# Gate products of a mixture of experts in four column groups of float32, behind the first up product

**Trace summary.** One profiled execution on the slowest core, in us unless ns is written; L12 is line 12 of the kernel. 1 busy time (PEld: TensorE's weight loads), 2 busy tenths in 40 slices (PEclk: granted clock), 3 DMA queues, 4 the chain that ended last, 5 costly groups with the idle time before them and its releaser, 6 DMA issues.

```text
span 1477.0 us, 18738 instructions
## 1 busy us (share of the span) xinstructions
PE 1397.8 (95%) x6856; PEld 1127.8 (76%) x6856; DVE 868.4 (59%) x1938; ACT 537.9 (36%) x1185; POOL 182.1 (12%) x200
## 2 busy tenths in 40 slices
PE   7889989988998869999999999999999999999997
PEld 5667867876876657888888888888888888888885
DVE  5666576576667659755456545547454555544655
ACT  2783585287279235323122113213123212212321
POOL 2322131132122125500000000000000000000000
PEclk9999989999999979999999999999999999999999
DMA  7613740770382044300011100010200101100100
GB/s 262 188 36 108 228 108 30 219 195 23 113 249 58 1 130 129 101 29 29 15 58 58 43 0 11 33 57 1 89 12 1 37 9 56 65 37 1 34 10 28
DMA packets 50988, 106.75 MB, mean 72 GB/s; under 512 B 6049, under 2 KB 11937, under 8 KB 49233
## 3 DMA queue, kind: packets, MB, share of 16 engines
q1 hardware_dynamic: 50896, 105.56, 23.5%
HBM read 73.99 MB, written 31.56 MB: 71 GB/s over the span
## 4 chain that ended last, share of the span: by engine, by line
PE 62%; DVE 1%; ACT 0%; DMA 0%; issue 0%; SPq 0%; POOLq 0%; POOL 0%; DVEq 0%
PE acc L1343 24%; PE ring L1272 24%; PE ring L1332 12%; PE ring L1296 1%; PE ring L1319 1%; PE acc L1389 1%; PE acc L1362 0%; DMA stage<-in_Wsu 0%; PE ring L1414 0%; DVE stats L1543 0%; DVE stage L1539 0%; DVE h_lo L1484 0%; DVE g_lo L1503 0%; DVE h L1497 0%; SPq L1128 0%
## 5 line engine op out<-in xcount | busy, mean ns | idle before, releaser
L1245 ACT ACTIVATE ring<-ring,b_sw 128x512 f32<-128x512 f32 x128 | 84.7, 662 | 386.1 <-PE ring L1332 386.0
L1497 DVE TENSOR_TENSOR h<-h,ring 128x512 f32<-128x512 f32 x128 | 87.5, 684 | 215.8 <-ACT ring L1245 215.8
L1272 PE MATMUL ring<-x_parts_hi,w_up_hi 128*128 128x512 f32 x512 | 201.6, 394 | 1.5 <-DVE w_up_lo L1455 1.1
L1272 PE MATMUL ring<-x_parts_lo,w_up_hi 128*128 128x512 f32 x512 | 200.4, 391 | 0.0
L1272 PE MATMUL ring<-x_parts_hi,w_up_lo 128*128 128x512 f32 x512 | 199.6, 390 | 0.0
L1231 ACT ACTIVATE h<-ring,b_up 128x512 f32<-128x512 f32 x128 | 88.3, 690 | 216.2 <-PE ring L1272 199.2
L475 ACT ACTIVATE a_probs<-a_probs,a_ntop 128x512 f32<-128x512 f32 (+3 forms) x256 | 140.6, 552 | 29.1 <-DVE a_ntop L812 25.4
L808 DVE CUSTOM_DVE_ANT_0 a_probs<-a_s,a_dist 128x512 f32<-128x512 f32 (+3 forms) x256 | 110.2, 486 | 59.8 <-PE a_s L662 58.7
L1483 DVE CAST h_hi<-h 128x512 fp32r<-128x512 f32 x128 | 54.5, 426 | 128.2 <-ACT h L1231 128.2
L1272 PEld LDWEIGHTS ring<-x_parts_hi,w_up_hi 128*128 128x128 f32 x512 | 96.3, 188 | 23.5 <-DVE w_up_lo L1455 1.8
L1272 PEld LDWEIGHTS ring<-x_parts_hi,w_up_lo 128*128 128x128 f32 x512 | 96.4, 188 | 20.6
(11 more groups left out here) (213 smaller groups left out, 2711.7 us busy)
## 6 DMA issues: line engine op xcount, KB each, us to landing
qk_parts<-a_nat SPq DMA_DIRECT2D x32, 512.0 KB, 3.0
a_stack_q<-qk_parts SPq DMA_DIRECT2D x48, 256.0 KB, 5.1
a_stack_k<-qk_parts SPq DMA_DIRECT2D x48, 256.0 KB, 6.5
wb<-expert_weights SPq DMA_DIRECT2D x48, 256.0 KB, 3.4
a_probs_t<-in_xt SPq DMA_DIRECT2D x4, 1024.0 KB, 5.0
a_x<-in_x SPq DMA_DIRECT2D x4, 1024.0 KB, 8.4
x_rows<-a_x SPq DMA_DIRECT2D x16, 256.0 KB, 6.2
stage<-x_rows SPq DMA_DIRECT2D x16, 256.0 KB, 4.7
```

The lines of the kernel that those rows point to most:

```text
L1245: act.activation(z[:], z[:], ACT.Silu, bias=b_sw[:, sw_of(u), m:m + 1]).then_inc(s_silu, 1)
L1272: mm = pe.matmul(bank(c, (f"h{m}", u))[:], w_up[a][:, u, k, m * P:(m + 1) * P], xt[b][:, k, :], start=(k == 0 and n == 0), stop=(k == KT - ...
L1497: dve.tensor_tensor(h[:, m, :], h[:, m, :], bank(c, (f"z{m}", u))[:], ALU.mult).then_inc(s_zread, 1)
```

**Starting point.**

- time, median of 3 runs: 1479.13 us (1477.08 to 1479.23)
- profiled execution: 1478.71 us, its span 1477.0 us
- mean granted TensorE clock: 0.98
- busy share of the span: PE 95%, DVE 59%, ACT 36%, POOL 12%

**Task.**

```python
for j in range(C):                       # C = 2
    gate = xt @ Wg[j] + bg[j]            # 512 -> 8 logits per token
    _, ids = jax.lax.top_k(gate, K)      # K = 6 of 8
    in_top = jax.nn.one_hot(ids, NE, dtype=gate.dtype).sum(-2) > 0
    w = jax.nn.softmax(jnp.where(in_top, gate, -jnp.inf), axis=-1)
    h = jnp.einsum('th,nhe->nte', xt, Wup) + bup[:, None, :]
    h = jax.nn.silu(jnp.einsum('nte,nef->ntf', h, Wsw) + bsw[:, None, :]) * h
    eo = jnp.einsum('nte,neh->nth', h, Wdn) + bdn[:, None, :]
    out = jnp.einsum('nth,tn->th', eo, w[:, :N])
    ...
    xt = res + out
```

**Modification.** The gate's weight tile holds plain float32 weights, 32 columns per k tile (8 used, the rest zero), and lies behind the identity in SBUF, no longer ahead of `rows`; the 960 bytes per partition that it took there are gone, so the tiles from `rows` to `ident` move down by as much. The gate products of a step run behind the first up product instead of between its parts. Each writes 32 rows of the bank: k tile k goes to rows 32k to 32k + 31, so four products lie in four column groups of TensorE, and two rounds (x hi, x lo) are added up there. The four k tiles are summed by the turning products, whose matrix now has 128 rows. ScalarE copies 128 rows instead of 16, behind its first copy of h. In the order of the ring, gate and the first h change places.

```diff
--- before.py
+++ after.py
@@ -942,6 +942,7 @@
     PIECE = 512
     STAGES = TT
     WB = 3
+    GW = P // KT
     LASTU = UNITS - 1
     ctx = ExitStack()
     with ctx:
@@ -954,7 +955,6 @@
         w_up = [sb(f"w_up_{s}", [P, UNITS, KT, E], F32R) for s in ("hi", "lo")]
         w_sw = [sb(f"w_sw_{s}", [P, 1 + N, ET, E], F32R) for s in ("hi", "lo")]
         w_dn = [sb(f"w_dn_{s}", [P, UNITS, ET, H], F32R) for s in ("hi", "lo")]
-        w_gate = sb("w_gate", [P, KT * C * 16 + 112], F32R)
         rows = sb("rows", [P, H], F32R)
         wt = sb("wt", [P, S], F32R)
         wb = sb("wb", [P, WB, S])
@@ -963,10 +963,10 @@
         gp = [sb(f"g_{s}", [P, ET, S], F32R) for s in ("hi", "lo")]
         stage = sb("stage", [P, STAGES, PIECE])
         ident = sb("ident", [P, P], F32R)
-        row_space = sb("row_space", [64, S])
-        gate_t = row_space[0:16, :]
-        w_rows = row_space[32:64, :]
-        fold = sb("fold", [16, 8])
+        w_gate = sb("w_gate", [P, KT * C * GW])
+        gate_t = sb("gate_t", [P, S])
+        w_rows = sb("w_rows", [32, S])[:]
+        fold = sb("fold", [P, 8])
         b_up = sb("b_up", [P, UNITS, ET])
         b_sw = sb("b_sw", [P, 1 + N, ET])
         b_gate = sb("b_gate", [P, C, NE])
@@ -989,7 +989,7 @@
         acc = [ctx.enter_context(nc.psum_tensor(f"acc{m}", [P, S], F32)) for m in range(KT)]
         ring = [ctx.enter_context(nc.psum_tensor(f"ring{m}", [P, S], F32)) for m in range(4)]
 
-        ORDER = [("gate", 0), ("h0", 0), ("h1", 0), ("h0", 1), ("z0", 0), ("z1", 0), ("h1", 1), ("z0", 1), ("z1", 1)]
+        ORDER = [("h0", 0), ("gate", 0), ("h1", 0), ("h0", 1), ("z0", 0), ("z1", 0), ("h1", 1), ("z0", 1), ("z1", 1)]
         for u in range(2, UNITS):
             ORDER += [("h0", u), *((("wt", u),) if u == SH else ()), ("h1", u), ("z0", u), ("z1", u)]
         SLOT = {key: n for n, key in enumerate(ORDER)}
@@ -1182,13 +1182,13 @@
 
             scratch = dif[:].rearrange("p a b c -> p (a b c)")[:, 0:P]
             for t, value in ((half[:], -0.5), (zero[:], 0.0), (scratch, 0.0), (fold[:], 0.0),
-                             (least[:], 2.0 ** -126), (pick[:], 0.0), (gate_t, 0.0)):
+                             (least[:], 2.0 ** -126), (pick[:], 0.0)):
                 step(pool.memset(t, value))
 
             mark(scratch, ALU.not_equal, 0, [[-1, P]], 1)
             pool.memset(half[:], -0.5).then_inc(s_prep, 1)
-            mark(fold[:], ALU.not_equal, 0, [[-1, NE]], 1)
-            mark(fold[:], ALU.not_equal, -NE, [[-1, NE]], 1)
+            for k in range(KT):
+                mark(fold[:], ALU.not_equal, -GW * k, [[-1, NE]], 1)
             step(pool.affine_select(out=least[:], in_=least[:], compare_op=ALU.is_ge, fill=0.0, base=0,
                                     pattern=[[-1, NE], [1, NE]], channel_multiplier=0))
             step(pool.memset(pick[0:16, 0:1], 1.0))
@@ -1221,8 +1221,6 @@
             act.wait_ge(s_small, 3)
             for c in range(B * C):
                 i, j = divmod(c, C)
-                act.wait_ge(s_slot, filled(c, ("gate", 0)))
-                act.activation(gate_t, bank(c, ("gate", 0))[0:16, :], ACT.Copy).then_inc(s_gatecopy, 1)
                 for u in range(UNITS):
                     for m in range(ET):
                         act.wait_ge(s_slot, filled(c, (f"h{m}", u)))
@@ -1230,6 +1228,9 @@
                             act.wait_ge(s_gsplit, ET * units(c, u - 1) + m + 1)
                         act.activation(h[:, m, :], bank(c, (f"h{m}", u))[:], ACT.Identity,
                                        bias=b_up[:, u, m:m + 1]).then_inc(s_h, 1)
+                        if u == 0 and m == 0:
+                            act.wait_ge(s_slot, filled(c, ("gate", 0)))
+                            act.activation(gate_t[:], bank(c, ("gate", 0))[:], ACT.Copy).then_inc(s_gatecopy, 1)
                         if u == SH and m == 0:
                             act.wait_ge(s_slot, filled(c, ("wt", u)))
                             act.activation(w_rows, bank(c, ("wt", u))[0:32, :], ACT.Copy).then_inc(s_wt, 1)
@@ -1283,6 +1284,7 @@
                     up_k(c, u, m, k)
 
             def gate_and_up(c):
+
                 i, j = divmod(c, C)
                 free(c, ("gate", 0))
                 free(c, ("h0", 0))
@@ -1291,15 +1293,16 @@
                         pe.wait_ge(s_xt, i * KT + k + 1)
                     elif i:
                         pe.wait_ge(s_xload[k], 16 * 2 * i)
-                    at = (j * KT + k) * 16
-                    for b in range(2):
-                        mm = pe.matmul(bank(c, ("gate", 0))[:], w_gate[:, at:at + P], xt[b][:, k, :],
-                                       start=(k == 0 and b == 0), stop=(k == KT - 1 and b == 1))
-                    if k == KT - 1:
-                        mm.then_inc(s_slot, 1)
                     if c == 0 and k == 0:
                         wait_split(pe, need["up", 0])
                     up_k(c, 0, 0, k)
+                for b in range(2):
+                    for k in range(KT):
+                        at = (j * KT + k) * GW
+                        mm = pe.matmul(bank(c, ("gate", 0))[GW * k:GW * (k + 1), :], w_gate[:, at:at + GW],
+                                       xt[b][:, k, :].bitcast(F32), start=(b == 0), stop=(b == 1),
+                                       skip_group_check=True)
+                mm.then_inc(s_slot, 1)
                 up(c, 0, 1)
 
             def last_up(c):
@@ -1441,12 +1444,11 @@
                 ins.then_inc(s_link, 1)
                 dve.wait_ge(s_link, count[0])
 
-            link(dve.memset(w_gate[:].bitcast(mybir.dt.uint32), 0))
+            link(dve.memset(w_gate[:], 0.0))
             dve.wait_ge(s_const, 16 * 4)
-            wg = w_gate[:, 0:C * KT * 16].rearrange("p (a n) -> p a n", n=16)
+            wg = w_gate[:].rearrange("p (a n) -> p a n", n=GW)
             raw = h[:, 0, 0:C * KT * NE].rearrange("p (a n) -> p a n", n=NE)
-            link(dve.tensor_copy(wg[:, :, 0:NE], raw))
-            dve.tensor_tensor(wg[:, :, NE:16], raw, wg[:, :, 0:NE].bitcast(F32), ALU.subtract).then_inc(s_gatew, 1)
+            dve.tensor_copy(wg[:, :, 0:NE], raw).then_inc(s_gatew, 1)
             dve.wait_ge(s_gatew, 1)
 
             def split_first(n):
```

**Effect.** Change in run time: -0.77%.

| | before | changed | ratio, 95% interval |
|---|---|---|---|
| time, median of 4 runs | 1478.32 us (1477.08 to 1479.23) | 1466.88 us (1462.97 to 1469.09) | 0.9923, 0.9902 to 0.9943 |
| profiled execution, span | 1478.71, 1477.0 us | 1469.09, 1467.4 us | |

The account below looks back on a forecast made before the run. The prediction took the feed forward to be bound by TensorE alone. Gate +4.5 us and start +0.5 us made about +5 us on 1479.1 us; it predicted 1483.5 us, range 1477.5 to 1489.0.

Parts of the forecast that it names:

- only the gate's own work would change TensorE's time: Whole feed forward: only gate and start terms were summed, about +5 us; up, z and down products were given no change.
- the start: First step: the first two gate products no longer run inside the wait for split weights, 2 x 0.23, +0.5 us.
- the strongest way to the other side: Gate at 1.8 us a step, nothing more, and 768 products from h at 0.226 instead of 0.233 us: about 1474 us.
- all ways to a faster kernel: Whole kernel: chance 0.17 that it gets faster, against 0.30 within 0.2% and 0.53 slower.
- Bound by TensorE alone: Feed forward: time given to or spared TensorE in a gate step moves the end by as much, unless a wait opens.
- The gate's own price: Each of eight gate steps: 2.4 us for the new products against 1.84 us, +0.56 us a step, +4.5 us in eight.
- The other way that the prediction left open: Gate steps: a third of the 3.30 us is entering and leaving, so a step costs 1.8 us, nothing more than before.
- The turning products as many: Turning products in each gate step: their count stays the same; no time was added for them.
- No new wait: Gate copy: it can still hide behind the second up product, twelve times 0.23 us, so no new wait was expected.

**Why the prediction was wrong.**

Forecast were 1483.5 us, 1477.5 to 1489.0, and a slower kernel; it took 1466.88 us, against 1478.32 us before.

**The main cause of the measured outcome.** The kernel got faster because tiles that the change only moved came to lie at a better distance from the weights. These tiles hold the parts of h, which the z products read, and of g, which the down products read. The gate's tile of 960 bytes stood ahead of `rows` and put the parts of h and g 64 bytes below x and the weights, modulo 256. With it gone, the products in which parts of h or g are the moving operand start 0.2267 us apart instead of 0.2333 us (0.2273 instead of 0.2296 us where g is stationary), which is 10.1 of the 11.55 us saved in steps two to eight. The kernel before with nothing but 64 unused bytes more ran in 1464.18 us, ratio 0.9914 (0.9880 to 0.9947), and its steps two to eight took 798.13 us, as the changed kernel's, against 809.68 us before; the changed kernel with 64 bytes put back ahead of `rows` took the time of the kernel before again, ratio 0.9992 (0.9974 to 1.0010).

**The step that failed: that only the gate's own work would change TensorE's time.** The prediction summed the gate and the start and took the feed forward's 3,840 up, z and down products as they were. It did name the mechanism, as the strongest way to the other side: that tiles with new addresses could let the products from h run as fast as the up products, 0.007 us each. But it gave all ways to a faster kernel 0.17 together, and counted the 768 products from h alone, 5 us. The 768 with g as moving side gain as much again, and the 768 with g as stationary side 0.0023 us each; together that is an estimated 12 us in eight steps, which the sum put at nothing. The clue was in the profile of before: products of one shape, float32r 128 by 128 by 512 at a granted clock of 1.00, with no wait, started 0.2267 us apart in one group and 0.2333 us in another. Such a steady difference between equal products wants a cause, and in the program they differ in where they read. The page of before shows it too, in the mean duration of one product (last number but one of each line, ns):

```profile
L1343 PE MATMUL acc<-g_lo,w_dn_hi 128*128 128x512 f32 x256 | 100.9, 394 | 0.0
...
L1332 PE MATMUL ring<-h_hi,w_sw_lo 128*128 128x512 f32 x256 | 100.9, 394 | 0.0
...
L1343 PE MATMUL acc<-w_dn_lo,g_hi 128*128 128x512 f32 x256 | 99.6, 389 | 0.0
```

394 ns stands beside 389 ns in products of the same shape and type. On the page of the changed kernel all z and down products have 389 or 390 ns.

**Bound by TensorE alone, so that every saving there moves the end: right.** From 1200 to 1300 us TensorE was busy for 100.00 us before and after, and the differences by group, with the 1.93 us by which the feed forward began later, add up to the difference of the spans within 0.1 us.

**The gate's own price, forecast as +0.56 us a step (2.4 us against 1.84): too high.** The two rounds took 0.926 us each from start to next start, 1.85 us a step, against 1.86 us for the eight products before. The forecast was scaled from a value product of the attention that kept TensorE for 3.30 us, by 1,024 of its 1,280 columns to 2.64 us, then cut to 2.4. That product ran its first 1.9 us at half the clock. In the same trace twelve of the sixteen value products lie wholly at a granted clock of 1.00, and each of them keeps TensorE for 2.36 us:

```profile
188.84 2.36 PE L678 MATMUL a_av<-a_probs_t,a_v 128*32 128x512 f32 x32
...
205.23 3.30 PE L678 MATMUL a_av<-a_probs_t,a_v 128*32 128x512 f32 x32
```

```profile
core 0: us, PE busy (x) PEld busy (x) DVE busy (x) ACT busy (x) POOL busy (x), PEclk, DMA share, GB/s
188.80:191.20 2.40, 2.40 (x34) 1.01 (x34) 2.37 (x10) 2.11 (x9) 2.10 (x2) 1.00 0.26 104
205.20:207.10 1.90, 1.90 (x13) 0.56 (x16) 1.55 (x9) 0.42 (x2) 0.00 (x0) 0.50 0.00 0
```

By the same scaling 2.36 us make 1.89 us, an estimate within 0.04 us of what was measured, and the forecast's +4.5 us in eight steps would have been +0.4. The other way that the prediction left open, a gate of 1.8 us because a third of the 3.30 us was entering and leaving, has the right number by luck: most of that third was the low clock. What the gate does cost stands behind it: with the old gate kept, its tile 64 bytes longer and the turning products over 128 rows, steps two to eight took 1.78 us less than in the changed kernel, 0.25 us a step, because the up products behind the column groups start late: the first one 0.34 us ahead of its follower, instead of 0.227, and the eleven behind it 0.232 us apart on average. The page "TensorE: Matmul & The Clock Gate" of the Trainium skill, section "Measured speedup vs the span model", counts about 4 ns for each further product of a pack on top of the duration of one. The trace agrees that they run side by side, with 6.7 ns between the starts of the four.

**The turning products as many, so as long: the count was right, the time was not.** The turning products are the small ones that bring the gate's result to one token per partition. There are eight records as before, but over 128 rows they take 0.806 us a step instead of 0.984, and the product ahead of them is followed sooner. In the kernel before with the gate's tile 64 bytes longer, steps two to eight took 798.13 us; with the turning products over 128 rows as well, and the gate still the old one, 796.35 us. The gain of 0.25 us a step happens to be the gate's loss, which is why the changed kernel and the one before with 64 bytes more end up level at 798.13 us.

**The start, forecast as +0.5 us for two gate products that no longer run inside the wait for the weights: about right, but the clock hid it.** The feed forward's first products run at 1.2 GHz, behind 8.9 us of waiting in the changed kernel:

```profile
core 0: us, PE busy (x) PEld busy (x) DVE busy (x) ACT busy (x) POOL busy (x), PEclk, DMA share, GB/s
540.00:546.00 6.00, 5.37 (x12) 3.79 (x12) 5.00 (x10) 2.94 (x5) 0.00 (x0) 0.50 0.72 224
```

```profile
540.63 0.76 PE L1273 MATMUL ring<-x_parts_hi,w_up_hi 128*128 128x512 f32 x1 [8.94 <-DVE w_up_lo L1457]
...
546.02 1.43 PE L1302 MATMUL ring<-x_parts_hi,w_gate 128*32 128x512 f32 x8
547.28 1.03 PE L1302 MATMUL ring<-x_parts_lo,w_gate 128*32 128x512 f32 x8
548.24 0.50 PE L1273 MATMUL ring<-x_parts_hi,w_up_hi 128*128 128x512 f32 x1
```

The first gate round took 1.26 us here, from 546.02 to 547.28 us, against 0.88 us in the second step. From the first up product the first step took 118.85 us, against 118.89 us before. The third, fifth and seventh step, whose products are nearly those of the first, went from 123.68 to 121.43 us, so the first step lost about 2.2 us of what it should have gained.

Two pairs of kernels, each with operands level and the old gate against the new, allow an estimate of the start's own price. The changed kernel took 118.85 us where the kernel before with 64 bytes more took 118.25, and the clock rose 6.2 and 5.8 us behind the first up product. With 256 bytes more between h and the weights the changed kernel took 117.35 us, where the old gate with turning products over 128 rows took 116.83, with a rise after 2.9 and 3.1 us. Up products start 0.427 us apart at 1.2 GHz (from 541.19 to 545.46 us, ten of them) and 0.227 us apart at 2.4, so a microsecond at the lower clock costs 0.47 us; with that allowed for, and in the second pair the 0.25 us that the new gate costs in any step, both pairs leave 0.4 us for the start.

Most of the rest is the clock. It rose 3.0 us behind the first up product in the kernel before and 6.2 us behind it in the changed one, an estimated 1.5 us. That the change caused this is not shown: with the new gate the clock rose after 2.9 and 3.0 us in two kernels and after 5.8 to 6.2 us in three, with the old one after 3.0, 3.1 and 5.8 us.

**No new wait: right.** From 600 to 1450 us TensorE is busy for all of the 850 us in either trace; the turning products start 0.23 us behind the last product of the second up, as any other product would, and ScalarE's copy of the gate had ended 2.2 us before them (664.88 against 667.04 us in the second step).

**What to carry to other kernels.**

Before and after any change of a tile's size or place, compare the start-to-start time of TensorE's products by group at full clock: if equal products differ (here 0.2267 against 0.2333 us), look at the distance in bytes between the moving and the stationary operand. In a kernel with thousands of float32r products it is worth making every such tile a multiple of 256 bytes and putting odd-sized ones behind them: 64 unused bytes gave 0.9% here, and the rewritten gate as a whole nothing. When a change moves tiles, test the move alone first; else its gain is credited to the wrong part, here to the column groups. And before a row of a trace is used as a price, read the granted clock of its stretch: value products of one shape took 2.36 us at 1.00 and 3.30 us where one began at 0.50.

**What the runs showed of the hardware.**

- **Distance between the two operands, modulo 256 bytes.** Level (the changed kernel, the one with everything moved by 64 bytes, the one with 256 more bytes between), float32r products of 512 columns start 226.7 ns apart in unbroken order. With the moving operand 64 bytes below the stationary one they start 233.3 ns apart in the kernel before and 233.6 ns in the changed kernel with 64 bytes put back; with it 64 bytes above, 229.6 ns and 229.7 to 230.1 ns. With h 32 above it is 232.8 ns, with g 128 off 232.7 to 233.2 ns. Products at distance 0 that follow slow ones take about ten starts to settle. That the weights of the next product are read while this one streams, and the two reads get in each other's way, would explain it; it is argued, not shown.
- The page "SBUF — State Buffer" of the Trainium skill, section "Who interferes with whom", gives TensorE two independent read ports, one for the moving operand and one for weight loads, and calls the port pair of VectorE and GpSimd the only source of contention. By this one would not expect the distance to matter; the measurements differ (1464.18 against 1477.43 us for 64 bytes), and they decide.
- **Rows of a product.** Eight records of turning products with 8 columns: 0.984 us over 16 rows, 0.806 us over 128, and the product ahead of them is followed 0.23 instead of 0.32 us later. In their middle they start 0.112 us apart either way; what the fewer rows cost among products over the whole array lies at the two edges.
- **The clock behind a wait.** The rise from 1.2 to 2.4 GHz came 2.9 to 6.2 us behind the first up product, in kernels of one and the same feed forward too (2.9 us with 256 bytes more between h and the weights, 6.2 us in the changed kernel): the first step took 117.35 and 118.85 us.
- **Column groups in float32.** A round of four groups with 512 columns is followed by the next after 0.93 us, four float32r products of the same columns take 0.91 to 0.93 us: the packing wins nothing over the split form, and the stretch costs about 0.25 us in the full products behind it.
